# A state-space convolution whose state decay moves from TensorE to ScalarE, VectorE and GpSimd

### What is the reference?

```python
def _get_kernel(log_dt, C, log_A_real, A_imag, length):
    Cc = C[..., 0] + 1j * C[..., 1]
    dt = jnp.exp(log_dt)
    A = -jnp.exp(log_A_real) + 1j * A_imag
    dtA = A * dt[:, None]
    P = dtA[:, :, None] * jnp.arange(length, dtype=jnp.float32)
    Cs = Cc * (jnp.exp(dtA) - 1.0) / A
    return 2.0 * jnp.einsum('hn,hnl->hl', Cs, jnp.exp(P)).real
...
mask = (jnp.arange(Lq) < length[:, None]).astype(u.dtype)
u_m = u * mask[:, None, :]
...
y = jnp.fft.irfft(u_f * k_f, n=n)[..., :Lq]      # causal convolution of u_m with K
y = y + u_m * D[:, None]
return x + y * mask[:, None, :]                  # x: (128 batch, 128 channels, 2048), float32
```

### What was edited?

The state product loses its 128 decay columns. A bank now holds the 256 output columns and, behind them, the projection of the chunk's inputs alone, which is copied (ScalarE) and turned (TensorE) as soon as the direct products are done. The decay is done element by element on a float32 state in SBUF: ScalarE multiplies the state with its halves exchanged by the imaginary part of the decay ("rotate", two instructions of 64 partitions), VectorE multiplies by the real part and adds the turned projection ("scale"), GpSimd adds both ("next_state"). High and low parts of the state are then made by ScalarE and GpSimd (before: ScalarE and VectorE). The decay matrices, two GpSimd instructions per channel, are no longer made. GpSimd's making of a channel's matrices is cut into pieces between these operations, the order of the operations on all engines is new, and output copies wait for both chunks of a quarter.

```diff
+HANDOFFS = 7
 
 
...
+        def place(d, old):
+
+            return min(2 * d + (0 if old else 1), 6)
+
+        def source(k, d, old):
+
+            return (k - 1, 3, False) if old and d == 0 else (k, d - 1, old)
+
+        def handoffs(k, d):
+
+            return [old for old in (True, False) if not (old and (first(k) or d == 3)) and not (not old and final(k))]
+
+        def arriving(k, d):
+
+            if d > 0:
+                return [(k, d - 1, old) for old in handoffs(k, d - 1)]
+            return [] if first(k) else [(k - 1, 3, False)]
+
+        def bank_of(d, old):
+
+            return ps_y[2 * (d % 2) + (0 if old else 1)]
...
             def step(k, u, q):
+                def next_state(d, old):
+                    n, p = rotation_no(k, d, old), place(d, old)
+                    eng.wait_ge(w_taken, state_no(k, d, old) + 1)
+                    eng.wait_ge(rotated, n * 2 + 2)
+                    eng.tensor_tensor(SF[:, p, :], Tr[:, p, :], Zr[:, p, :], ALU.add).then_inc(s_next, 1)
+
+                def state_lo(j, d, old):
+                    p = place(d, old)
+                    eng.wait_ge(s_hi, state_no(j, d, old) + 1)
+                    eng.tensor_tensor(S[:, p, 1, :], SF[:, p, :], S[:, p, 0, :].bitcast(F32), ALU.subtract).then_inc(s_split, 1)
+
                 if first(k):
...
+                generated = iter(())
...
-                if u == 2 and q is not None:
-                    arguments(q + 2)
+                    generated = matrices(k + 3, (u + 3) % UNROLL, quad)
+                for d in range(4):
+                    for made in arriving(k, d):
+                        state_lo(*made)
+                    if d < 2:
+                        next(generated, None)
+                        next(generated, None)
+                    if d == 1:
+                        next(generated, None)
+                    for old in handoffs(k, d):
+                        if old or d > 0:
+                            next_state(d, old)
+                    if d == 1 and u == 2 and q is not None:
...
-                def state_copy(d, old):
-                    eng.wait_ge(y_ready, y_no(k, d, old) + 1)
-                    eng.activation(ST[:, copy_no(pk, d, old) % 2, :], ps_y[y_no(pk, d, old) % 4][:, CH:CH + P],
-                                   ACT.Copy).then_inc(copied, 1)
-
-                def state_hi(d, old):
-                    n, pn = turn_no(k, d, old), turn_no(pk, d, old)
-                    eng.wait_ge(turned, n + 1)
-                    eng.activation(S[:, pn % 4, 0, :], ps_state[pn % 2][:, 0:P], ACT.Copy).then_inc(s_hi, 1)
-
...
+                def rotate(d, old):
+                    p, src = place(d, old), place(*source(k, d, old)[1:])
+                    r = u if old else (u + 1) % UNROLL
...
+                    else:
+                        eng.wait_ge(s_next, rotation_no(*source(k, d, old)) + 1)
+                    for half in (slice(0, N), slice(N, P)):
+                        other = slice(N, P) if half.start == 0 else slice(0, N)
+                        eng.activation(Zr[half, p, :], SF[other, src, :], ACT.Copy, scale=lam[other, r, 1:2]).then_inc(rotated, 1)
+
+                def state_hi(j, d, old):
+                    if d == 0 and not old:
...
+                    else:
+                        eng.wait_ge(s_next, rotation_no(j, d, old) + 1)
...
+                    eng.activation(S[:, place(d, old), 0, :], SF[:, place(d, old), :], ACT.Copy).then_inc(s_hi, 1)
+
+                def projected_copy(d, old):
+                    n, pn = state_no(k, d, old), state_no(pk, d, old)
+                    eng.wait_ge(w_ready, n + 1)
...
+                    eng.activation(WT[:, pn % 2, :], bank_of(d, old)[:, CH:CH + P], ACT.Copy).then_inc(copied, 1)
+
+                def inputs_hi(d):
                     if exists(k, 2):
                         for g in INPUT_GROUPS[d]:
                             split_hi(group_no(k, g), group_no(pk, g) % 2, u_hi(g, (u + 2) % UNROLL))
-                    if d == 0 and not first(k):
-                        state_copy(d, True)
+
+                if not first(k):
+                    eng.wait_ge(y_ready, y_no(k - 1, 1) + 1)
+                for d in range(4):
+                    for made in arriving(k, d):
+                        state_hi(*made)
+                    for old in handoffs(k, d):
+                        if old or d > 0:
+                            rotate(d, old)
+                    if True in handoffs(k, d):
+                        projected_copy(d, True)
+                    if d == 0:
+                        inputs_hi(d)
+                    if False in handoffs(k, d):
+                        projected_copy(d, False)
+                    if d > 0:
+                        inputs_hi(d)
+                    if d == 2 and exists(k, 3):
+                        if not first(k):
+                            eng.wait_ge(y_ready, y_no(k - 1, 3) + 1)
+                        q_hi_of(k + 3, (u + 3) % UNROLL)
                     if d == 3 and exists(k, 3):
                         split_hi(group_no(k, 4), group_no(pk, 4) % 2, TPK[:, (u + 3) % UNROLL, 0, CH:])
-                    if not first(k) and d < 3:
-                        state_hi(d, True)
-                    if not final(k):
-                        state_copy(d, False)
...
-                def state_lo(d, old):
-                    n, pn = turn_no(k, d, old), turn_no(pk, d, old)
-                    eng.wait_ge(s_hi, n + 1)
-                    eng.tensor_tensor(S[:, pn % 4, 1, :], ps_state[pn % 2][:, 0:P], S[:, pn % 4, 0, :].bitcast(F32),
-                                      ALU.subtract).then_inc(s_split, 1)
...
+                def first_state():
+                    n, pn = state_no(k, 0, False), state_no(pk, 0, False)
+                    eng.wait_ge(turned, n + 1)
+                    eng.tensor_copy(SF[:, place(0, False), :], ps_state[pn % 2][:, 0:P]).then_inc(w_taken, 1)
...
+                def scale(d, old):
+                    n, pn = state_no(k, d, old), state_no(pk, d, old)
+                    p, src = place(d, old), place(*source(k, d, old)[1:])
+                    r = u if old else (u + 1) % UNROLL
+                    eng.wait_ge(turned, n + 1)
...
+                    else:
+                        eng.wait_ge(s_next, rotation_no(*source(k, d, old)) + 1)
+                    eng.scalar_tensor_tensor(Tr[:, p, :], SF[:, src, :], lam[:, r, 0:1], ps_state[pn % 2][:, 0:P],
+                                             ALU.mult, ALU.add).then_inc(w_taken, 1)
...
+                def output(ku, kd, number):
+
...
+                    else:
+                        eng.wait_ge(y_ready, number + 1)
+                    eng.memset(waited[:, kd:kd + 1], 0.0)
+                    if not first(ku):
+                        ins = eng.copy_predicated(x_all[:, u, CH * (4 + kd):CH * (5 + kd)], mask[:, kd, 0, :],
+                                                  bank_of(kd, True)[:, 0:CH])
+                    if not final(ku):
+                        ins = eng.copy_predicated(x_all[:, (u + 1) % UNROLL, CH * kd:CH * (kd + 1)], mask[:, kd, 1, :],
+                                                  bank_of(kd, False)[:, 0:CH])
+                    ins.then_inc(y_out, 1)
...
                 for d in range(4):
-                    if not (first(k) and d == 0) and not (final(k) and d > 0):
-                        state_lo(d, False)
-                        if d == 0:
-                            output(u, 3, 3)
-                        else:
-                            output((u + 1) % UNROLL, d - 1, y_no(pk, d - 1, False))
-                    if d == 2 and exists(k, 3):
-                        q_lo_of((u + 3) % UNROLL)
+                    if d > 0:
+                        output(k, d - 1, y_no(k, d - 1))
...
                     if exists(k, 2):
                         for g in INPUT_GROUPS[d]:
                             u_lo(group_no(k, g), group_no(pk, g) % 2, g, (u + 2) % UNROLL)
-                    if not first(k) and d < 3:
-                        state_lo(d, True)
-                        output(u, 4 + d, y_no(pk, d, True))
-                    if d == 1 and exists(k, 3):
+                    if d == 2 and exists(k, 3):
                         k_lo_of(k + 3, (u + 3) % UNROLL)
-                    if d == 3 and u == 0 and q is not None:
-                        decay_scalars(q + 1)
+                        q_lo_of((u + 3) % UNROLL)
+                    for old in handoffs(k, d):
+                        if old or d > 0:
+                            scale(d, old)
+                        else:
+                            first_state()
...
                     if d == 3 and exists(k, 3):
                         matrices_lo(group_no(k, 4), group_no(pk, 4) % 2, (u + 3) % UNROLL)
                     for piece in table_pieces(k, u, d, q):
                         reduce_and_magnitudes(1 if first(k) else q + 2, piece)
```

(88 more changed lines are left out.)

165 lines of the change are left out of this document (78 added, 87 removed).

### What does the profiler show before the change?

The page is one execution under the profiler, slowest core; times in us unless marked ns, Lnnn a source line. Parts: engine busy times, 40 slices in busy tenths (PEclk is TensorE's granted clock), DMA queues, the critical chain, the costliest instruction groups (busy, mean ns, idle before and its releaser), DMA issues.

```text
span 1739.5 us, 44283 instructions
## 1 busy us (share of the span) xinstructions
PE 1702.5 (98%) x12164; PEld 1688.3 (97%) x12164; DVE 1298.4 (75%) x3538; ACT 976.1 (56%) x2965; POOL 745.4 (43%) x1538
## 2 busy tenths in 40 slices
PE   3999999999999999999999999999999999999998
PEld 2999999999999999999999999999999999999998
DVE  7777777777777777777777777777777777777774
ACT  3555555555555555555555555555555555555553
POOL 5445434444444444344444344444444443544430
PEclk9999999999999999999999999999999999999999
DMA  3455655655555555455445545545554554555453
GB/s 91 139 169 187 181 181 173 188 182 173 190 180 180 180 181 189 165 190 186 174 177 186 187 166 192 182 175 187 177 187 169 187 192 167 186 180 184 166 195 128
DMA packets 81183, 306.58 MB, mean 176 GB/s; under 512 B 10897, under 2 KB 48402, under 8 KB 48530
## 3 DMA queue, kind: packets, MB, share of 16 engines
q1 hardware_dynamic: 81170, 306.42, 51.6%
HBM read 167.90 MB, written 138.48 MB: 176 GB/s over the span
## 4 chain that ended last, share of the span: by engine, by line
PE 97%; DVE 2%; ACT 0%; issue 0%; SPq 0%; DMA 0%; POOL 0%; ACTq 0%; DVEq 0%; POOLq 0%
PE ps_y L795 76%; PE ps_split L821 13%; PE ps_state L866 6%; PE ps_split L813 2%; PE ps_split L814 1%; DVE pair L635 0%; DVE pair L629 0%; DVE dve_prod L273 0%; ACT state_t L517 0%; DVE readout_real L691 0%; DMA d_in<-in_L_cond_D 0%; DVE state L750 0%; DVE red L572 0%; DVE e_t L592 0%; ACT readout_real L493 0%
## 5 line engine op out<-in xcount | busy, mean ns | idle before, releaser
L795 PE MATMUL ps_y<-readout_decay,state 128*128 128x384 f32 (+1 forms) x2688 | 658.5, 353 | 3.2 <-DVE state L750 3.2
L293 POOL TENSOR_TENSOR readout_decay<-fold,lam_s 128x128 fp32r<-128x128 f32 x254 | 97.9, 407 | 861.1 <-PE ps_y L795 861.1
L523 ACT ACTIVATE state<-ps_state 128x128 fp32r<-128x128 f32 x896 | 247.1, 276 | 384.5 <-PE ps_state L866 375.1
L757 DVE COPY_PREDICATED x<-mask,ps_y 128x256 f32<-128x256 uint8 x1024 | 450.7, 440 | 0.4 <-issue 0.4
L795 PEld LDWEIGHTS ps_y<-readout_decay,state 128*128 128x128 f32 x2688 | 422.9, 191 | 4.2 <-DVE state L750 4.2
L750 DVE TENSOR_TENSOR state<-ps_state,state 128x128 fp32r<-128x128 f32 x896 | 260.5, 291 | 217.9 <-ACT state L523 216.6
L517 ACT ACTIVATE state_t<-ps_y 128x128 f32<-128x128 f32 x896 | 248.3, 277 | 235.0 <-PE ps_y L795 235.0
L821 PE MATMUL ps_split<-ident,x 128*128 128x128 f32 x2048 | 289.8, 274 | 4.2 <-POOL u0lo L422 3.6
L821 PEld LDWEIGHTS ps_split<-ident,x 128*128 128x128 f32 x2048 | 244.5, 142 | 14.4 <-POOL u0lo L422 4.4
L866 PE MATMUL ps_state<-ident,state_t 128*128 128x128 f32 x896 | 247.0, 276 | 1.5 <-ACT state_t L517 1.5
L795 PE MATMUL ps_y<-toeplitz_proj_k,u0hi 128*128 128x256 f32 (+2 forms) x1024 | 235.7, 313 | 0.6 <-issue 0.6
(11 more groups left out here) (144 smaller groups left out, 2615.6 us busy)
## 6 DMA issues: line engine op xcount, KB each, us to landing
x<-in_x SPq DMA_DIRECT2D x128, 1024.0 KB, 5.5
out<-x SPq DMA_DIRECT2D x127, 1024.0 KB, 4.4
toeplitz_proj_k<-k_pad SPq DMA_DIRECT2D x256, 128.0 KB, 4.1
k_pad<-toeplitz_proj_k SPq DMA_DIRECT2D x128, 32.0 KB, 2.0
out<-x SPq DMA_DIRECT2D x1, 640.0 KB, 3.0
out<-x SPq DMA_DIRECT2D x3, 128.0 KB, 1.7
c_in<-in_L_cond_C SPq DMA_DIRECT2D x1, 64.0 KB
k_pad<-zero SPq DMA_DIRECT2D x1, 64.0 KB, 11.9
```

What stands on the lines that cost most here:

```text
L293: eng.tensor_tensor(QL[:, r, i, NQ:NQ + P].rearrange("p (a m) -> p a m", a=2), m, v[:, i, :, :], ALU.mult).then_inc(gen_ready, 1)
L523: eng.activation(S[:, pn % 4, 0, :], ps_state[pn % 2][:, 0:P], ACT.Copy).then_inc(s_hi, 1)
L757: eng.copy_predicated(x_sb[channel_place][:, cols], mask[:, cols], ps_y[number % 4][:, 0:CH]).then_inc(y_out, 1)
L795: ins = eng.matmul(dst, lhs[i == 2], rhs[i == 1], start=first and i == 0, stop=i == 2, skip_group_check=True)
```

### How fast was the old version?

| what | before |
|---|---|
| median of 3 runs | 1741.51 us (1741.46 to 1741.79) |
| the profiled execution, its own time | 1741.18 us |
| its span in the trace | 1739.5 us |
| TensorE (PE) busy | 1702.5 us, 98% |
| VectorE (DVE) busy | 1298.4 us, 75% |
| ScalarE (ACT) busy | 976.1 us, 56% |
| GpSimd (POOL) busy | 745.4 us, 43% |
| chain of waits that ends last | PE 97%, DVE 2% |

### What was predicted before the run?

TensorE bounds the kernel before; afterwards a ring per quarter through ScalarE, VectorE and GpSimd: 15.7 us per channel, less a tenth 14.1, times 128 channels plus 45 us gives 1850, stated as 1830 us for better interleaving (1670 to 1950).

### Did it help?

Slower: a run takes 43.5% more time than it did.

The changed kernel takes 2499.49 us (median of 4 runs, 2498.51 to 2500.79) against 1741.49 us (median of 4, 1741.44 to 1741.79): 758 us more, a ratio of 1.435 (95% interval 1.433 to 1.438).

A forecast was written before the change was run, and what follows sets the result against it.

The forecast's parts named there:

- the ring: Once per quarter: ScalarE's high parts, rotations, copies, input split; VectorE's low part, scaling; GpSimd's sum, without overlap; 14.1 us per channel.
- the rivals: Follow-up runs' alternatives, no chance stated: added instructions fill engines or disturb each other; or the three-engine recurrence is too long in any order.
- TensorE loses the lead: State products shorten from 0.77 to 0.60 us per three, 131 us in all; TensorE alone would end near 1610 us.
- the length of the ring: Quarters 1, 2, 3 and 0 at 4.2, 5.4, 2.4 and 3.7 us: 15.7 us per channel, 14.1 after overlap.
- The tenth: Taken off the channel's 15.7 us because instructions following each other on one engine overlap at their ends: 14.1 us.
- The rotation: ScalarE's state operation in the ring, priced like each ScalarE operation of 128 columns at 0.277 us.
- Sum and scaling: GpSimd's sum and VectorE's scaling in each round, priced at 0.407 and 0.291 us.
- The other side: Back-to-back ScalarE operations cost much less than listed, the ring closes within TensorE's shorter quarter: 1620 us; faster given 0.25.

### Why the direction was right and the size far off

**The main cause.** The changed kernel is slower because each quarter of a channel waits for a ring through ScalarE, VectorE and GpSimd: ScalarE's high parts and rotations, its copies of the projections and its split of the inputs, VectorE's low part of those inputs and its scaling, GpSimd's sum, and from there ScalarE again. One round takes 3.5 to 5.9 us, four make a channel, 19.2 us against 13.24 before. Two kinds of run show it. With all instructions kept, but the state's operations reading a constant, so that no quarter waits for the one before, the kernel took 1915.2 instead of 2499.5 us. With nothing but places in the queues of VectorE, ScalarE and GpSimd changed, and every dependence kept, it took 1995.2 us. So two thirds (504 of 758 us) come from what the queues put into the ring, and not from the amount of work; some 40 of them, by the estimate under the rivals, are the price of TensorE's lower clock, which stood at its upper level in that run. The other 254 us were not taken apart: without the recurrence, and with VectorE scaling first, the kernel still took 125 us more than the one before.

**Right: TensorE loses the lead.** The prediction had the state products at 0.17 us less each, 131 us in all, and TensorE no longer setting the pace. In the changed kernel a state product takes 0.40 us from start to start, against 0.61 in a spot of the kernel before, and TensorE is busy for 73% of the span instead of 98%; it waits 646 us for ScalarE's copies alone. That TensorE by itself would end near 1610 us, as the prediction also says, no run shows: in the three runs with the shortest times, at a granted clock of 0.999 to 1.000, its busy time was 1697 to 1724 us, against 1702.5 before.

**Right: the ring.** The prediction named its members and their order, and they are those of the trace. The place where it hurts most was right too: with VectorE's scaling moved ahead of the low parts, the time fell to 2112.5 us. In the changed kernel a turned projection stands ready while VectorE's queue waits for the inputs: the scaling came at 1005.24 us, right behind the low part that started at 1004.63 after VectorE had waited 4.13 us for ScalarE. The Trainium skill, Perfetto Trace Analysis, section Tensor Engine Instruction (MATMUL, LD_WEIGHTS), says that ScalarE, VectorE and GpSimd work through their instructions strictly first in, first out; the trace agrees, as that scaling did not pass the waiting low part.

**Wrong: the length of the ring.** The prediction added listed durations to 15.7 us per channel, took off a tenth for overlap (14.1 us, hence 1850 us, and 1830 for better interleaving) and gave 1950 us as the upper end. Measured are 19.2 us:

| quarter | predicted, before the tenth | measured in one channel |
|---|---|---|
| 1 | 4.2 | 4.90 |
| 2 | 5.4 | 5.85 |
| 3 | 2.4 | 3.47 |
| 0 | 3.7 | 4.22 (5.0 to 5.8 in others) |
| sum | 15.7 | 18.44 (mean of all channels 19.2) |

- *The tenth.* It was taken from how instructions overlap that follow each other on one engine. Such overlaps exist (two copies took 0.45 us), and rotations, scaling and sum apart the four rounds were shorter than their listed durations, but by 0.4 us only. A ring is also made of hand-overs between engines, and these add time: 0.18 us passed from the end of a scaling to the sum, and 0.03 or 0.11 from a sum to the high part, 1.0 us in the four rounds. So nothing was to be taken off, and 0.6 us to be added. The tenth alone is 1.6 us per channel, or 200 us (without it the same sum gives 15.7 x 128 + 45 = 2055 us).
- *The rotation.* It was priced as a copy of 128 columns, 0.277 us. It takes 0.399, and four in a row 1.67 us, since they didn't overlap. Twelve per channel at about 0.42 instead of 0.277 us make 1.7 us, or 220 us. With a constant factor instead of one per partition a rotation took 0.308 us and the kernel 2336.0 us, 164 us less, some 140 of which are the rotations' own. The Trainium skill, ScalarE: Activation LUTs, section What ACT_TABLE_LOAD costs, puts an instruction on a tile of 128 partitions with immediate scale and bias at 186 ns and 0.833 ns per column, and each per-partition pointer operand at 93 ns more; an estimate from it for 128 columns is 293 and 386 ns, and the trace has 308 and 399. The same section lets instructions in a row overlap by about 93 ns, which these rotations, of 64 partitions each, did not: four took 1.30 us even with the constant.
- *Sum and scaling.* They were priced by GpSimd's 0.407 and VectorE's 0.291 us of the kernel before, and took 0.468 and 0.342: 0.1 us per round, 0.4 us per channel.
- *What was left out.* The tenth (1.6), the rotations (1.7), sum and scaling (0.4) and the hand-overs less the overlaps (0.6) make 4.3 us, the way from 14.1 to the 18.44 of that channel. The other 0.7 us to the mean of 19.2 lie in quarter 0. In every fourth channel it took 5.8 instead of 4.2 us, because GpSimd was at its tables and pieces of matrices when the sum could have started: 0.4 us per channel in the mean, some 50 us. In 45 of 119 channels it took 5.0 to 5.4 us, with TensorE's granted clock at its lower level for a part of it: 0.3 us per channel in the mean, some 40 us. The prediction's sum had neither.

**The other side.** The prediction gave a quarter of its chances to ScalarE's operations being so cheap in a row that TensorE's 1620 us would come out. The trace of the changed kernel speaks against that: high parts and copies do overlap (two in 0.45 to 0.51 us), but they were the smaller part of the ring, and the rotations didn't overlap. And even without any recurrence, with VectorE's better order, the kernel took 1866.6 us. That last 125 us over the kernel before was seen in the waits of that run (142 us of ScalarE for TensorE's direct products, 98 us of TensorE for ScalarE's copies), but not taken apart; that these waits cause it is not shown.

**Rivals.** That the engines slow each other down finds no support in instructions that both kernels have: a low part of the inputs takes 0.689 us before and after, a copy of 128 columns 0.277, a GpSimd product of 128 x 256 elements 0.621 and 0.625. TensorE's granted clock had a mean of 0.955 in the changed kernel: most stretches stand at 1.00 (2.4 GHz), some hold time at 1.2 GHz (the mean is 0.74 from 1032 to 1036 us; in the 12 us before, TensorE had been busy for 7.9). A mean of 0.955 between the two levels is 9% of the span at the lower one. What it costs shows in quarter 0, 0.8 us more where such a stretch falls into it, in 45 of 119 channels: some 40 of 758 us. In the run without the recurrence and in the one with new places in three queues the mean was 1.000.

### What carries over to other kernels?

When work moves from a full engine to three that have room, don't add up busy shares: write down, for each queue, what stands in front of the operation that closes the recurrence, and add the full durations and hand-overs once around the ring. Put the members of a recurrence first in every in-order queue, and behind nothing that waits for another engine. But look for the next ring when one is opened: copies moved to the front of ScalarE's queue put TensorE into the ring and made the kernel 132 us slower than without that move.

### What did the runs show of the hardware that was not expected?

- A ScalarE multiplication by a factor per partition took 0.399 us for 64 x 128 elements, with a constant factor 0.308 us; four in a row took 1.67 and 1.30 us, so they did not overlap, while two copies of 128 columns (128 x 128 elements each) took 0.45 us.
- A GpSimd sum of two 128 x 128 tiles took 0.468 us, where an instruction of the same size with broadcast operands had taken 0.407 us in the kernel before.
- From the end of VectorE's scaling to the start of GpSimd's sum 0.18 us passed, and from the end of the sum to the start of ScalarE's high part 0.03 or 0.11 us, where the waiting engine had nothing else to do.
